# An attention and FFN kernel on eight cores: shift columns, b2 additions, border columns and the last layer's X change engines and places

**Profiler page.** The page is one execution under the profiler, slowest core; times in us unless marked ns, Lnnn a source line. Parts: engine busy times, 40 slices in busy tenths (PEclk is TensorE's granted clock), DMA queues, the critical chain, the costliest instruction groups (busy, mean ns, idle before and its releaser), DMA issues. The chain is left out here.

```text
span 363.6 us, 5317 instructions; the slowest of 8 cores (358.5 to 363.6 us)
## 1 busy us (share of the span) xinstructions
PE 312.4 (86%) x1778; PEld 216.9 (60%) x1778; DVE 281.0 (77%) x766; ACT 219.5 (60%) x354; POOL 190.7 (52%) x295
## 2 busy tenths in 40 slices
PE   2439978899798779989979968899896999999995
PEld 0437857458367557846836846685582576354484
DVE  3999997677999989868797998885947947936521
ACT  2887477694582266689248225767925754845732
POOL 1416454398426658569842565767998644700000
PEclk9967999999999699999989969999999999999999
DMA  6999312300110000014111000300240000000101
GB/s 172 268 300 294 121 59 60 115 0 2 58 60 0 0 0 3 0 59 134 42 59 58 2 0 0 116 2 0 71 161 2 1 3 0 0 2 0 58 2 58
DMA packets 11436, 21.27 MB, mean 59 GB/s; under 512 B 1425, under 2 KB 8081, under 8 KB 11282
## 3 DMA queue, kind: packets, MB, share of 16 engines
q1 hardware_dynamic: 11120, 20.88, 18.3%
q10 hardware_dynamic: 290, 0.07, 0.1%
HBM read 19.89 MB, written 1.05 MB: 58 GB/s over the span
## 5 line engine op out<-in xcount | busy, mean ns | idle before, releaser
L1207 PE MATMUL agg<-X,prob 128*128 128x257 f32 x288 | 75.0, 415 | 5.4 <-ACT prob L943 5.2
L1207 PEld LDWEIGHTS agg<-X,prob 128*128 128x128 f32 x288 | 58.1, 208 | 17.3 <-ACT prob L943 8.7
L1271 PE MATMUL ff<-w2s,prob 128*128 128x256 f16 x576 | 65.0, 273 | 0.6 <-DVE prob L579 0.6
L336 POOL TENSOR_TENSOR prob<-prob,nbr_t 128x512 f32<-128x512 f32 x40 | 49.5, 1256 | 27.3 <-DVE prob L527 27.3
L1271 PEld LDWEIGHTS ff<-w2s,prob 128*128 128x128 f16 x576 | 56.0, 98 | 8.6 <-DVE prob L579 1.5
L1247 PE MATMUL work<-inT,w1s 128*128 128x512 f16 x192 | 47.6, 388 | 10.1 <-DVE prob L579 7.3
L895 ACT ACTIVATE h<-h,shift,rstd 128x256 f32<-128x256 f32 x48 | 27.9, 599 | 42.6 <-DVE shift L456 42.1
L943 ACT ACTIVATE prob<-prob,s 128x512 f32<-128x512 f32 x48 | 34.0, 718 | 27.1 <-POOL prob L336 25.0
L319 POOL TENSOR_TENSOR var_e<-mv,eps_row 128x1 f32<-128x1 f32 (+1 forms) x66 | 15.0, 227 | 60.0 <-DVE mv L564 21.5
L1247 PE MATMUL agg<-inT,w1s 128*128 128x512 f16 x192 | 44.3, 381 | 0.4 <-DVE prob L579 0.4
L320 POOL TENSOR_TENSOR rstd<-var_e,neg_half 128x1 f32<-128x1 f32 (+1 forms) x66 | 38.2, 579 | 5.2
(11 more groups left out here) (139 smaller groups left out, 566.1 us busy)
## 6 DMA issues: line engine op xcount, KB each, us to landing
chunk<-in_w SPq DMA_DIRECT2D x20, 512.0 KB, 4.5
prob<-in_adj SPq DMA_DIRECT2D x8, 512.0 KB, 13.8
row_s<-in_rows SPq DMA_DIRECT2D x1, 1536.0 KB, 26.8
h<-in_x SPq DMA_DIRECT2D x2, 512.0 KB, 6.1
nbr<-in_x SPq DMA_DIRECT2D x2, 512.0 KB, 4.1
attn_row<-in_attn_rows SPq DMA_DIRECT2D x1, 512.0 KB, 26.5
out<-nbr_t SPq DMA_DIRECT2D x2, 256.0 KB, 2.1
out<-nbr_t SPq DMA_DIRECT2D x4, 128.0 KB, 1.9
```

The source lines that it names most:

```text
L336: pool.tensor_tensor(prob[:, 1 - half, t], prob[:, 1 - half, t], nbr_t[:, t, half * U:(half + 1) * U], ALU.subtract)\
L1207: ins = pe.matmul(sum_bank[half][r][:, 0:D + 1], prob[:, 1 - half, t, r * P:(r + 1) * P], X[:, t, :], start=(t == 0 or bool(near) and t == ...
L1271: ins = pe.matmul(ff[r % 2][:, 0:D], hid[:, k, i, r * P:(r + 1) * P], w2s[:, slot, j, k], start=(k == 0 and i + j == 0), stop=(k == KH - 1 ...
```

**Old kernel.**

| what | before |
| --- | --- |
| time, median of 3 runs | 365.13 us (364.38 to 365.25) |
| profiled execution, its own time | 365.41 us |
| its span, slowest core (all cores) | 363.6 us (358.5 to 363.6) |
| TensorE matmul busy | 312.4 us (86%), 1778 instructions |
| VectorE busy | 281.0 us (77%), 766 |
| ScalarE busy | 219.5 us (60%), 354 |
| GpSimd busy | 190.7 us (52%), 295 |
| shift columns on VectorE (L456) | 54, 11.8 us busy, 20.3 us idle before them, 20.2 of it for GpSimd's rstd |
| normalisations on ScalarE (L895) | 48, 27.9 us busy, 42.6 us idle before them, 42.1 of it for a shift |

**Reference program.**

```python
x = layernorm(x)                                   # 1024 rows of 256, on each core
for l in range(3):                                 # three graph layers
    si, sj = x @ attn_w[l, :d], x @ attn_w[l, d:]
    scores = leaky(si[:, :, None] + sj[:, None, :] + attn_b[l])    # slope 0.2
    attn = softmax(where(adjacency or own node, scores, -inf))
    h = layernorm(x + attn @ x, g1[l], beta1[l])
    ff = gelu(h @ W1[l] + b1[l]) @ W2[l] + b2[l]
    x = layernorm(h + ff, g2[l], beta2[l])
x = x_input + x                                    # x_input: the input before the first layernorm
# then a block with its own layernorm and attention, two experts (FFN), a last product, and its residual
```

**Change tried.**

- Shift columns: of all first norms, and of half A's second norms, GpSimd makes them right behind each power; VectorE keeps those of half B's second norms and of the start and the front.
- b2: GpSimd's `add_b2` of half B is placed between the powers of half A's second norms, not ahead of them all.
- Border: half A's scores of the next layer are scaled by rstd in one operation (`near_scores`); half B's columns s8, s2, c8 are made by ScalarE (`far_columns`), not by VectorE.
- X: in the first two layers X is h x g2 only, without beta2. The rows of attention sum to 1, so the missing beta2 comes back as twice beta2 in the residual, which GpSimd adds into h by itself (`residual`), after X is marked ready, in place of the second operation of `affine`.
- Last layer: VectorE adds beta2 to the input rows and makes X of half A (`last_affine`); GpSimd did both.
- Opening (first layer): half B's masks on VectorE are tiles 3 and 6, not 2, 4 and 7; two weight splits and one part of the row preparation move behind the scores of half B.

New semaphores and one column `attn_bias8` are left out of the diff.

```diff
...
-DVE_MASKS = [((0,) if l == 0 else (UR,), (2, 4, 7) if l == 0 else (3,))[half] for l in range(L) for half in range(HALVES)]
+DVE_MASKS = [((0,) if l == 0 else (UR,), (3, 6) if l == 0 else (3,))[half] for l in range(L) for half in range(HALVES)]
...
+    def pool_shift(kind, t, count):
+        pool.wait_ge(rstd_ready[kind], count)
+        pool.tensor_scalar(shift[:, kind, t:t + 1], mv[:, kind, t, 0:1], rstd[:, kind, t:t + 1], -1.0, ALU.mult, ALU.mult)\
+            .then_inc(shift_ready[kind], 1)
+    def first_power(u, r):
+        t = u % HALVES * UR + r
+        power(0, t, t + 1, u * UR + r + 1)
+        pool_shift(0, t, u * UR + r + 1)
+    def second_power(u, r):
+        t = u % HALVES * UR + r
+        power(1, t, t + 1, u * UR + r + 1)
+        if u % HALVES == 0:
+            pool_shift(1, t, u * UR + r + 1)
+    def front_power(kind, r):
+        power(kind, r, r + 1, r + 1)
     def own_edge(it):
...
         pool.wait_ge(z_ready, u * UR + r + 1)
-        step(pool.tensor_tensor(X[:, t, 0:D], h[:, t], row_s[:, l, 2], ALU.mult))
-        pool.tensor_tensor(X[:, t, 0:D], X[:, t, 0:D], row_s[:, l, 3] if l < L - 1 else x_in[:, t], ALU.add)\
-            .then_inc(x_ready, 1)
+        ins = pool.tensor_tensor(X[:, t, 0:D], h[:, t], row_s[:, l, 2], ALU.mult)
+        if l < L - 1:
+            ins.then_inc(x_ready, 1)
+        else:
+            step(ins)
+            pool.wait_ge(xin_ready, NT)
+            pool.tensor_tensor(X[:, t, 0:D], X[:, t, 0:D], x_in[:, t], ALU.add).then_inc(x_ready, 1)
+    def residual(u, r):
+        l, half = divmod(u, HALVES)
+        t = half * UR + r
+        pool.wait_ge(x_ready, u * UR + r + 1)
+        if u == r == 0:
+            pool.wait_ge(betas_doubled, 1)
+        pool.tensor_tensor(h[:, t], X[:, t, 0:D], row_s[:, l, 3], ALU.add).then_inc(residual_ready, 1)
...
             mask(B, t)
+        if l:
+            residual(A - 1, 0)
+            residual(A - 1, 1)
         for r in range(UR):
-            power(0, r, r + 1, A * UR + r + 1)
+            first_power(A, r)
+        if l:
+            residual(A - 1, 2)
+            residual(A - 1, 3)
         for r in range(UR):
-            power(0, UR + r, UR + r + 1, B * UR + r + 1)
-            if l == L - 1 and r % 2:
-                pool.wait_ge(xin_loaded, HALVES * 16)
-                for t in range(UR + 2) if r == 1 else range(UR + 2, NT):
-                    step(pool.tensor_tensor(x_in[:, t], x_in[:, t], row_s[:, l, 3], ALU.add))
+            first_power(B, r)
         if l == 0:
...
             add_b2(A, r)
-        for r in range(UR):
-            add_b2(B, r)
-        for half in range(HALVES):
-            u, t0 = HALVES * l + half, half * UR
-            if l < L - 1 and half:
-                for do, r in ((power, 0), (mask, 0), (power, 1), (affine, 0), (power, 2), (mask, 1), (power, 3), (mask, 2),
-                              (affine, 1), (affine, 2), (mask, 3), (affine, 3)):
-                    if do is power:
-                        power(1, t0 + r, t0 + r + 1, u * UR + r + 1)
-                    else:
-                        do(u if do is affine else u + 1, r)
-            elif half == 0:
-                for r in range(UR + 1):
-                    if r < UR:
-                        power(1, t0 + r, t0 + r + 1, u * UR + r + 1)
-                    if r:
-                        affine(u, r - 1)
-                    if l == L - 1 and r == UR - 1:
-                        power(2, 0, 1, 1)
-                if l == L - 1:
-                    for kind, r in ((2, 1), (3, 0), (2, 2), (3, 1), (2, 3), (3, 2), (3, 3)):
-                        power(kind, r, r + 1, r + 1)
+        if l < L - 1:
+            for r in range(UR):
+                second_power(A, r)
+                add_b2(B, r)
+            for r in range(UR):
+                affine(A, r)
+                residual(A, r)
+            for do, r in ((second_power, 0), (mask, 0), (second_power, 1), (affine, 0), (second_power, 2), (mask, 1),
+                          (second_power, 3), (mask, 2), (affine, 1), (affine, 2), (mask, 3), (affine, 3)):
+                do(B + 1 if do is mask else B, r)
+        else:
+            second_power(A, 0)
+            add_b2(B, 0)
+            second_power(A, 1)
+            front_power(2, 0)
+            add_b2(B, 1)
+            second_power(A, 2)
+            front_power(2, 1)
+            front_power(3, 0)
+            add_b2(B, 2)
+            second_power(A, 3)
+            front_power(2, 2)
+            front_power(3, 1)
+            add_b2(B, 3)
+            for kind, r in ((2, 3), (3, 2), (3, 3)):
+                front_power(kind, r)
...
             need(done[r])
-            dve.scalar_tensor_tensor(h[:, tile[r]], sums[r][:, 0:D], rden[:, tile[r]:tile[r] + 1], X[:, tile[r], 0:D],
+            if l:
+                dve.wait_ge(residual_ready, (l - 1) * NT + tile[r] + 1)
+            dve.scalar_tensor_tensor(h[:, tile[r]], sums[r][:, 0:D], rden[:, tile[r]:tile[r] + 1],
+                                     h[:, tile[r]] if l else X[:, tile[r], 0:D],
                                      ALU.mult, ALU.add).then_inc(agg_moved, 1)
...
-    def first_shift(u, r):
-        dve.wait_ge(rstd_ready[0], u * UR + r + 1)
-        t = u % HALVES * UR + r
-        make_shift(0, t, t + 1)
     def turned_low(u, d):
...
             reduce(h[:, t], attn_row[:, l + 1, 1], ALU.mult, ALU.add, 0.0, s_raw[:, t, 1:2])
+            if half == 0:
+                n = reduce(h[:, t], attn_row[:, l + 1, 0], ALU.mult, ALU.add, 0.0, s_raw[:, t, 0:1])
         need(n)
...
         if l + 1 < L:
-            reduce(h[:, t], attn_row[:, l + 1, 0], ALU.mult, ALU.add, 0.0, s_raw[:, t, 0:1])
-            need(steps[0])
+            if half:
+                reduce(h[:, t], attn_row[:, l + 1, 0], ALU.mult, ALU.add, 0.0, s_raw[:, t, 0:1])
+                need(steps[0])
+            else:
+                dve.wait_ge(var_ready[1], u * UR + r + 1)
             step(dve.scalar_tensor_tensor(s_mid[:, t], neg_sum[:, l + 1], mv[:, 1, t, 0:1], s_raw[:, t], ALU.mult, ALU.add))
+    def near_scores(l):
+        need(steps[0])
+        dve.wait_ge(rstd_ready[1], (HALVES * l + 1) * UR)
+        dve.tensor_tensor(s_ij[:, 0:UR], s_mid[:, 0:UR], rstd[:, 1, 0:UR].unsqueeze(2).to_broadcast([P, UR, 2]), ALU.mult)\
+            .then_inc(s_ready, UR)
+    def add_last_beta(half):
+        dve.wait_ge(xin_loaded, HALVES * 16)
+        for t in range(half * UR, (half + 1) * UR):
+            dve.tensor_tensor(x_in[:, t], x_in[:, t], row_s[:, L - 1, 3], ALU.add).then_inc(xin_ready, 1)
+    def last_affine(r):
+        dve.wait_ge(z_ready, (GNN - HALVES) * UR + r + 1)
+        dve.tensor_tensor(X[:, r, 0:D], h[:, r], row_s[:, L - 1, 2], ALU.mult).then_inc(last_scaled, 1)
+        dve.wait_ge(last_scaled, r + 1)
+        dve.wait_ge(xin_ready, NT)
+        dve.tensor_tensor(X[:, r, 0:D], X[:, r, 0:D], x_in[:, r], ALU.add).then_inc(x_ready, 1)
+        front_stats(0, r)
...
                     step(dve.tensor_tensor(attn_row[:, i, w], attn_row[:, i, w], row_s[:, i - 1, 2], ALU.mult))
+            dve.tensor_tensor(row_s[:, 0:L - 1, 3], row_s[:, 0:L - 1, 3], row_s[:, 0:L - 1, 3], ALU.add)\
+                .then_inc(betas_doubled, 1)
         if part == 2:
...
             need(step(dve.tensor_scalar(neg_sum[:, 1:L], neg_sum[:, 1:L], -1.0, None, ALU.mult)))
+            need(step(dve.tensor_scalar(attn_bias8[:, 1:L], attn_bias[:, 1:L], 1.0 - SLOPE, None, ALU.mult)))
...
             score_rows(0)
-            score_rows(1)
         else:
...
             scores(B, t)
-            if l == 0 and t in (4, 6):
-                split_low(next(chunks))
         if l == 0:
+            score_rows(1)
+            split_low(next(chunks))
+            split_low(next(chunks))
...
         first_sums(A, (2, 3))
-        for r in range(UR):
-            first_shift(A, r)
         if l == 0:
...
             split_low(next(chunks))
+        if l + 1 == L:
+            add_last_beta(0)
         first_sums(B, (0, 1))
+        if l + 1 == L:
+            add_last_beta(1)
         if 0 < l < L - 1:
             split_low(next(chunks))
-        first_shift(B, 0)
-        first_shift(B, 1)
         for d in range(KD):
...
         first_sums(B, (2, 3))
-        first_shift(B, 2)
-        first_shift(B, 3)
         for k in range(KH):
...
             second_sum(A, r)
-            if r:
-                second_shift(A, r - 1)
             second_stats(A, r)
+            if l + 1 == L and r:
+                last_affine(r - 1)
             if r == 1:
...
                 split_low(next(chunks))
-        second_shift(A, UR - 1)
         if l + 1 < L:
+            near_scores(l)
             columns(l + 1, 0)
-        if l + 1 == L:
-            front_stats(0, 0)
-            front_stats(0, 1)
+        else:
+            front_first(0, 0)
         for k in range(KH):
...
             if l + 1 == L:
-                if k < 6:
```

(28 more changed lines are left out.)

**Outcome.** The edit cost 1.4% of the run time.

The changed kernel took 370.33 us (median of 4 runs, 369.91 to 370.65) against 364.8 us (median of 4 runs, 364.38 to 365.25) of the kernel before: ratio 1.0143, 95% interval 1.0127 to 1.0159. It is 5.5 us slower.

The account below looks back on a forecast made before the run. The prediction took TensorE to bound the kernel, busy 312.4 of 363.6 us. Gains of 1.3 + 2.9 + 1.5 + 2.6 + 1.5 = 9.8 us, less 2 us charged, left about 7.8: 357.3 us, range 351 to 363.5.

Parts of the forecast that it names:

- charge set too low: GpSimd's shift behind each power delays each half's last row about half a microsecond; with residuals and VectorE's X, 2 us charged.
- borders: At the two layer borders, far columns move from VectorE to ScalarE ahead of the row maxima: 1.3 us won twice.
- VectorE's waits for shifts: VectorE waiting for GpSimd's powers delays hidden tiles' low halves: 1.3 us won in the last layer, 1.5 in earlier ones.
- the last layer's hidden stage of half B: Last layer: b2 spread out and input additions off GpSimd take back 2.9 us of TensorE's 2.95 us stand.
- The opening: First layer: one mask and two weight splits leave VectorE's path, against 3.6 us of exponential waits: 1.5 us won.
- The rival of the prediction: GpSimd's longer power chain delays transpositions and first sums, about 1 us in six halves: 368 us; chance of slower 0.11.
- The sum: Whole kernel: gains 1.3 + 2.9 + 1.5 + 2.6 + 1.5 = 9.8 us, less 2 us charged, leaving about 7.8 us.

Follow-up runs that it names:

- run 0: Not a label: 0 is a core. The next run repeated the changed kernel with first norms' shifts on VectorE: 380.05 us.

**Why the prediction was wrong.**

The prediction was 357.3 us (351 to 363.5), faster; measured were 370.33 us, 5.5 us slower than before.

The main cause, shown: GpSimd works its list in order, and the change put the power of half A's last row, in the last layer, behind a power that waits for VectorE and behind a b2 addition. TensorE stood 4.3 us for one hidden tile. The hidden stage of half B, from TensorE's first hidden product to its first second product, took 17.4 us instead of 14.8, and 13.5 once that single power was moved ahead of the two. With it moved the kernel took 363.07 us, ratio 0.9971 (0.9936 to 1.0007) to the kernel before; the unaltered change, measured later, with no stretch at a clock of 0.81 in its profile, took 367.37 us, ratio 1.0072 (1.0047 to 1.0097). That is about 4 us between two kernels that differ in one line's place (4.3 by the medians, 3.7 by the ratios, each beside the kernel before on a chip of its own). It takes away the loss that does not go with the clock.

A second part, observed but not isolated: the first measurement was 370.33 us, with four stretches in which the granted clock of four cores was 0.81; the same kernel with no such stretch in its profile took 367.37. So about 3 us of the 5.5 went with the clock or with something else that differed between the two measurements, and 2.6 to 2.8 with the order of the work. With the low parts of the operands zeroed, the profile had no such stretch either and the time was 369.38 us: the clock alone does not explain the loss. What calls the stretches forth stays open.

A third part: even with the power moved, 1 to 2 us were won, not clear of noise, where 7.8 were forecast. Added up by stages, most of that shortfall is a charge set too low (half B's aggregation grew by 6.4 us, where 2 us were charged for all that is new on GpSimd and VectorE) and borders that gave half of what was counted.

Step by step:

- That VectorE's waits for shifts hold up half A's hidden products was right, and worth more than said: with the clock at full level these stages went from 13.8 to 11.3, 12.7 to 12.0 and 13.2 to 11.4 us in the three layers, 5.0 us where 1.3 in the last layer and 1.5 in the earlier ones were counted, together 2.8. Half B's hidden stages of the earlier layers show no clear gain: the second layer's took 13.9 us on four cores before and 15.4 to 15.6 on the others, and 13.6 on all after; the first layer's 13.1 to 14.8 before and 13.6 to 15.3 after.
- That the last layer's hidden stage of half B wins 2.9 us once b2 is spread and the input additions are gone was the step that failed. The prediction counted which work leaves GpSimd, and did not walk the new list: which item waits for whom, in order. The stage lost 2.6 us. The mechanism was there: with the power moved the stage wins 1.3 us on core 3 and 2.2 on others. One reading was off as well: GpSimd's input additions end at 256.2 us in the kernel before, and VectorE's wait of 4.92 us starts at 268.0, so b2 additions alone run beside it; the input additions only push those back.
- The borders were to win 1.3 us each from the columns that ScalarE takes. The columns went, and about half of that came: from half B's first second product of one layer to half B's first aggregation of the next, the medians of the eight cores are 36.6 and 36.7 us before and 36.0 and 36.0 with the power moved (on core 3 the second border went from 36.1 to 36.0 only). TensorE still waits for the score columns row by row (6.6 us then, 5.9 now).
- The opening was to win 1.5 us. The waits for exponentials did fall, from 3.6 to 1.0 us (2.0 to 2.2 on three cores when the kernel was measured again), but the first layer's aggregation of half B grew from 19.0 to 22.6 us. That was GpSimd's shifts: with the power moved and the first norms' shifts back on VectorE the median of the eight cores was 18.1 us, where it was 19.0 before the change and 22.9 with the power moved alone.
- The charge of half a microsecond for a shift behind each power, 2 us in all, was too small: aggregation of half B grew by 1.4 us in the second and third layer and by 3.6 in the first, 6.4 in sum, more than the 5.0 that half A's hidden stages won. With the first norms' shifts back on VectorE these stages shrank to 19.2, 16.2 and 16.2 us and the hidden ones grew to 14.0, 12.8 and 14.0; with the power moved too the kernel took 363.49 us, against 363.07 with the power moved alone, so that these shifts bring nothing in sum. The rival of the prediction, that the longer chain of powers makes TensorE wait for each turn, 1 us in six halves (368 us), named this and its size; it was not the main cause, since half A's hidden stages won 5.0 of it back.
- The sum took all waits at one clock. After the stop of 4.3 us TensorE's granted clock was 0.50 (1.2 GHz) up to 288 us, so that the stop cost more than its length: six matmuls took 2.74 us there against 1.47 before it.

**What to carry to other kernels.**

When work moves between engines that each run a fixed list, walk the new list item by item and ask for each wait which other engine's item it needs, and what that item itself waits for; here one item behind a dependent one cost about 4 us, more than the rest of the change had won. Count the busy time that leaves an engine only after that. And when the same matmuls take longer, look at the granted clock by stretch and core and measure the kernel again, before a cause is sought in the program.

**What the runs showed of the hardware.**

A GpSimd instruction of 128x1 elements took eight times its usual length beside a VectorE pair. Timeline of the changed kernel, first layer, GpSimd and then VectorE (x2: two weight splits in one row):

```profile
56.09 0.26 POOL L331 TENSOR_SCALAR shift<-mv,rstd 128x1 f32<-128x1 f32 x1
...
57.24 2.12 POOL L331 TENSOR_SCALAR shift<-mv,rstd 128x1 f32<-128x1 f32 x1
```

```profile
56.99 2.33 DVE L627 SCALAR_TENSOR_TENSOR w2s<-chunk,w2s 128x1024 f16<-128x1024 f32 x2
59.24 0.22 DVE L595 RECIPROCAL rden<-ff 128x1 f32<-128x1 f32 x2
```

The shift, 0.26 us in the median of its 36, ends when the second of two weight splits ends, not the first; the turn of half A waits behind it, which is part of the first layer's 3.6 us. The Trainium skill, "SBUF — State Buffer", "Who interferes with whom", says that a VectorE instruction with two inputs in SBUF contends with GpSimd's reads, and the trace agrees: the splits read two such operands. That a GpSimd instruction can be held over two VectorE instructions in a row is what this trace adds.

The 0.81 clock came in two shapes: four stretches at the same stages on all cores of die 0, and, in the changed kernel with the first norms' shifts back on VectorE (380.98 and 380.05 us), 80 us and more without a break on pairs of cores (2 and 3, and for longer 4 and 5; in the next run 0 and 1, 6 and 7), while the other pair of the same die stood at 1.00. Nothing here shows what decides between them. By its mean clocks the kernel before shows pairs too, at 0.85 to 0.91 in seven of its 26 executions beside the experiments.
